# Two buffers for the split queries and keys in the first and fourth attention, and the wait for a batch's transfers moved to the sync engine

**Trace summary.** The page is one execution under the profiler, slowest core; times in us unless marked ns, Lnnn a source line. Parts: engine busy times, 40 slices in busy tenths (PEclk is TensorE's granted clock), DMA queues, the critical chain, the costliest instruction groups (busy, mean ns, idle before and its releaser), DMA issues. The chain is left out here.

```text
span 3399.2 us, 64276 instructions
## 1 busy us (share of the span) xinstructions
PE 2593.2 (76%) x19163; PEld 1688.3 (50%) x19188; DVE 2044.0 (60%) x5334; ACT 1321.0 (39%) x2884; POOL 911.5 (27%) x1025
## 2 busy tenths in 40 slices
PE   4888524316878888686958987688879988986999
PEld 3666324214655656535945554566544443444444
DVE  5777672127877888432247776677555566845555
ACT  1556301002655655432416665256532232134221
POOL 2322106852333333254522322334200010001000
PEclk6999666555999999797968997699879988986999
DMA  3333302344333332023421110333200004400000
GB/s 75 51 50 41 134 38 51 50 80 52 50 48 48 47 46 36 33 100 105 144 78 24 25 23 12 42 48 50 49 2 1 0 6 99 99 7 30 1 0 25
DMA packets 154485, 161.36 MB, mean 47 GB/s; under 512 B 30280, under 2 KB 126416, under 8 KB 149712
## 3 DMA queue, kind: packets, MB, share of 16 engines
q1 hardware_dynamic: 127664, 134.21, 20.7%
q0 software_dynamic: 25376, 21.83, 3.2%
q10 hardware_dynamic: 1152, 1.61, 0.1%
HBM read 52.94 MB, written 28.69 MB: 24 GB/s over the span
## 5 line engine op out<-in xcount | busy, mean ns | idle before, releaser
L569 ACT ACTIVATE a1PR<-bank 128x384 f32<-128x384 f32 x512 | 242.6, 492 | 148.3 <-PE bank L626 145.3
L792 DVE TENSOR_REDUCE a1NM<-bank 128x3 f32<-128x384 f32 x512 | 262.9, 548 | 35.2 <-PE bank L608 33.3
L795 DVE TENSOR_REDUCE a2NMQ<-bank 128x2 f32<-128x512 f32 x256 | 168.2, 685 | 64.6 <-PE bank L612 64.4
L569 ACT ACTIVATE a2PR<-bank 128x512 f32<-128x512 f32 x256 | 149.7, 596 | 95.4 <-PE bank L630 93.4
L792 DVE TENSOR_REDUCE a4NM<-bank 128x3 f32<-128x384 f32 x256 | 136.4, 552 | 57.0 <-PE bank L608 55.3
L792 DVE TENSOR_REDUCE a0NM<-bank 128x3 f32<-128x384 f32 x256 | 137.4, 553 | 53.9 <-PE bank L608 51.3
L624 PE MATMUL bank<-a1QH,a1KH 128*128 128x128 bf16 x512 | 116.2, 228 | 57.9 <-ACT a1PR L569 42.1
L569 ACT ACTIVATE a4PR<-bank 128x384 f32<-128x384 f32 x256 | 121.4, 490 | 88.1 <-PE bank L626 87.1
L569 ACT ACTIVATE a0PR<-bank 128x384 f32<-128x384 f32 x256 | 120.1, 489 | 73.0 <-PE bank L626 72.3
L1369 ACT ACTIVATE f2eSG<-bank 128x512 f32<-128x512 f32 x96 | 57.3, 597 | 192.9 <-PE bank L1316 179.7
L1369 ACT ACTIVATE f3eSG<-bank 128x512 f32<-128x512 f32 x88 | 52.6, 597 | 188.6 <-PE bank L1316 188.6
(11 more groups left out here) (644 smaller groups left out, 7885.5 us busy)
## 6 DMA issues: line engine op xcount, KB each, us to landing
lVB<-lV SPq DMA_DIRECT2D x64, 256.0 KB
yWT<-in_w SPq DMA_DIRECT2D x40, 256.0 KB, 3.1
a1QH<-a1SPL SPq DMA_DIRECT2D x96, 64.0 KB
a1KH<-a1SPL SPq DMA_DIRECT2D x96, 64.0 KB
a1QH<-a1QH SPq DMA_DIRECT2D x96, 64.0 KB
a1KH<-a1KH SPq DMA_DIRECT2D x96, 64.0 KB
rows_by_slot<-uZB SPq DMA_DIRECT2D x5, 1040.0 KB
yXG<-rows_by_slot SPq DMA_DIRECT2D x40, 130.0 KB, 3.3
```

What stands on the lines that cost most here:

```text
L569: nc.scalar.activation(PR[:, h % 8, :], bank[2 + h % 2][:, 0:NC], ACT.Exp, scale=SCALE)\
L792: v.tensor_reduce(NM3[:, h, :], S_BANK[h % 3][:, 0:NC].rearrange("p (n k) -> p n k", n=3), AX, ALU.max, negate=True).then_inc(s_used.sem, 1)
L795: v.tensor_reduce(NMQ[:, :, h], S_BANK[h % 3][:, 0:NC].rearrange("p (n k) -> p n k", n=2), AX, ALU.max, negate=True).then_inc(s_used.sem, 1)
```

**Old kernel.**

| what | value |
|---|---|
| time, median of 3 | 3390.85 us |
| profiled execution: its own time, its span | 3401.01 us, 3399.2 us |
| mean granted TensorE clock | 0.848 |
| a0 phase, 60 to 300 us: PE, DVE, ACT, POOL busy | 198.4, 175.8, 134.7, 75.9 us of 240 |
| a4 phase, 2150 to 2390 us: PE, DVE, ACT, POOL busy | 204.9, 179.5, 132.0, 96.0 us of 240 |
| DMA share in the two stretches | 0.37, 0.37 |

**Computes.**

```python
h = _layernorm(x, axis=-1) * (1 + ca) + sa
x = x + ga * _L0_attn_ref(h, w_qkv, w_out, bandha_gate)     # a0
...
scores = jnp.einsum('bhqd,bhkd->bhqk', q, k) / jnp.sqrt(jnp.float32(HEAD_DIM))   # a4, q and k rotated
scores = jnp.where(causal, scores, -jnp.inf)
attn = jax.nn.softmax(scores, axis=-1)
out = jnp.einsum('bhqk,bhkd->bhqd', attn, v)
return out.transpose(0, 2, 1, 3).reshape(B, S, D) @ wo
```

**Change tried.** SPL gets a second place where LEAD is even, in a0 and a4 (batch b uses place b mod 2); in a1 and a2 it keeps one, and nothing changes there. ScalarE's high cast waits for the transfers of batch b - 2 rather than b - 1. The sync engine now waits for `parts_sent` of batch b - 1 before it starts the transfers of batch b.

```diff
-        SPL = sb("SPL", [P, R, 3, 2, T], BF16)
+        SPLS = 2 if LEAD % 2 == 0 else 1
+        SPL = sb("SPL", [P, SPLS, R, 3, 2, T], BF16)
...
                         after(sp, st_ready, b - LEAD)
+                        if SPLS == 2:
+                            after(sp, parts_sent[r], b - 1)
...
-                            sp.dma_start(QH[group(first_q[a]), j, heads, :], SPL[:, r, a, 0, :]).then_inc(sent.sem, 16)
-                            sp.dma_start(KH[group(first_k[a]), j, kheads, :], SPL[0:KR, r, a, 1, :]).then_inc(sent.sem, 16)
+                            sp.dma_start(QH[group(first_q[a]), j, heads, :], SPL[:, j % SPLS, r, a, 0, :]).then_inc(sent.sem, 16)
+                            sp.dma_start(KH[group(first_k[a]), j, kheads, :], SPL[0:KR, j % SPLS, r, a, 1, :]).then_inc(sent.sem, 16)
...
                                 after(act, f_ready, b, None if rope else r + 1)
-                                after(act, parts_sent[r], b - 1)
-                                nc.scalar.copy(SPL[:, r, 0, :, :], QKF[:, :, :]).then_inc(hi_ready.sem, 1)
+                                after(act, parts_sent[r], b - SPLS)
+                                nc.scalar.copy(SPL[:, (m + LEAD - 1) % SPLS, r, 0, :, :], QKF[:, :, :]).then_inc(hi_ready.sem, 1)
...
```

More of the change, by code:

```diff
@@ L495, in step @@
                                 after(pool, lo_ready, b, r)
-                                nc.gpsimd.tensor_tensor(RES[:, :, :], QKF[:, :, :], SPL[:, r, 0, :, :], ALU.subtract)\
+                                nc.gpsimd.tensor_tensor(RES[:, :, :], QKF[:, :, :], SPL[:, (m + LEAD - 1) % SPLS, r, 0, :, :], ALU.subtract)\
                                     .then_inc(res_ready.sem, 1)
                                 after(pool, mid_ready, b, r + 1)
-                                nc.gpsimd.tensor_tensor(SPL[:, r, 2, :, :], RES[:, :, :], SPL[:, r, 1, :, :], ALU.subtract)\
+                                nc.gpsimd.tensor_tensor(SPL[:, (m + LEAD - 1) % SPLS, r, 2, :, :], RES[:, :, :], SPL[:, (m + LEAD - 1) % SPLS, r, 1, :, :], ALU.subtract)\
                                     .then_inc(lo_ready.sem, 1)
@@ L554, in step @@
                                 after(act, f_ready, b, None if rope else r + 1)
-                                after(act, parts_sent[r], b - 1)
-                                nc.scalar.copy(SPL[:, r, 0, :, :], QKF[:, :, :]).then_inc(hi_ready.sem, 1)
+                                after(act, parts_sent[r], b - SPLS)
+                                nc.scalar.copy(SPL[:, (m + LEAD - 1) % SPLS, r, 0, :, :], QKF[:, :, :]).then_inc(hi_ready.sem, 1)
                             if h == L_SPLIT[r] + 2:
                                 after(act, res_ready, b, r + 1)
-                                nc.scalar.copy(SPL[:, r, 1, :, :], RES[:, :, :]).then_inc(mid_ready.sem, 1)
+                                nc.scalar.copy(SPL[:, (m + LEAD - 1) % SPLS, r, 1, :, :], RES[:, :, :]).then_inc(mid_ready.sem, 1)
                     if has(-1, t):
```

**Estimate beforehand.** The prediction took a ring through the transfers to bound a0: 3390.85 - 13.7 (0.65 us in each of 13 + 8 batches) - 4 (some 2 us per phase) = 3373 us, with 3355 to 3387 to hold it 8 times in 10.

**After the run.** Run time stayed within half a per cent, down by 0.42%.

| | before | after |
|---|---|---|
| time, median of 8 executions each | 3392.64 us | 3380.93 us |
| ratio, 95% interval | | 0.9958 [0.9941, 0.9976] |
| profiled execution: time, span | 3401.01, 3399.2 us | 3393.0, 3391.2 us |
| first to last batch's first transfer, a0 | 254.7 us | 243.3 us |
| the same, a4 | 257.9 us | 255.4 us |

The ratio is a gain of 14.2 us (8.1 to 20.0 us) of 3392.64; the two medians lie 11.7 us apart, a little nearer than the ratio says. The two phases are 11.4 and 2.5 us shorter in the traces. They are measured from the first start of the ZR transfers, which head each batch's transfers, to that of the sixteenth batch. The rest of the kernel is the same code; a2, unchanged too, took 4.9 us longer in the trace after (285.5 against 280.6 us), so one trace alone can't carry differences of this size.

What follows compares the result with a forecast made beforehand.

Steps and rivals of the forecast that it cites:

- The ring is the limit: In a0, transfers bound the turns of 17.2 and 16.15 us; the sync engine now waits for the same transfers.
- ScalarE's waits for the transfers: In a0 28.7 us and in a4 18.7 us; not won in full, the stall moves to TensorE.
- The first attention's share: In a0, 0.65 us saved in each of 13 batches gated by the transfers, plus some 2 us from slots and turns.
- 2 us of slack: In each phase, TensorE's later need of the transfers, with unequal turns evened out, should give some 2 us.
- The fourth attention's share: In a4, 0.65 us saved in each of 8 batches gated by the transfers, plus some 2 us from slots and turns.
- the count of batches that the transfers gate: In a4, 8 batches where ScalarE waits for the transfers, 0.65 us each; the other half waits for rotated queries and keys.
- The way to a slower time: Stall in TensorE's order holds back transposed scores and products with V, about 3400 us; chance 0.06 for slower by over 0.2%.

**Why the prediction held in a0 and was too high in a4.**

The change made the kernel 14.2 us faster (8.1 to 20.0), by the ratio 0.9958 of its time to the one before, with an interval clear of no change; 17.7 us were forecast, which lies in the interval.

**The main cause.** In the first attention the time of a batch, a turn, is set by a ring: the sync engine starts the 14 transfers of a batch, the last one lands about 4 us after the last start, and only then may the next batch's first transfer start. Before the change ScalarE's cast into the single buffer stood inside this ring, as it waited for the landing and the transfers waited for it. The second buffer takes it out. The median turn of the ring went from 16.59 and 16.42 us (two traces without the change there) to 15.98 and 15.76 us (two with it), 0.64 us per batch on average, against 0.62 us for the cast and 0.03 for its hand-over. That this is the cause was tested: with one more small transfer of 0.58 us put into the ring, and all the rest of the change kept, the kernel took 3397.99 us, 1.0003 (0.9987 to 1.0019) of the kernel before.

**The ring is the limit and the sync engine's new wait keeps it.** Forecast, and right in the first attention. After the change the sync engine waits there for the landing in 15 turns of 15, 53.0 us in all. With this wait taken away too, and one semaphore for even and one for odd batches, the kernel got 26 us faster than before instead of 14, and the first attention took 233.6 us instead of 243.3.

**ScalarE's waits for the transfers, 47.4 us in both phases, are not won, as TensorE needs the same transfers.** Right. In the first attention ScalarE's idle time ahead of the cast fell by 23.5 us, while its waits for TensorE's transposed scores grew by 11.9 us. TensorE had waited 14.6 us for ScalarE's exponentials and 1.6 for the transfers before; after, it waited 0.2 and 8.8 us. In the kernel with the added transfer ScalarE was as free, TensorE waited 14.9 us for the transfers, and nothing was gained.

**The first attention's share: 0.65 us in 13 batches and 2 us of slack, 10.5 us.** Right as a sum: by the traces 9.9 us, and the change made there alone gave 12.9 us (7.5 to 18.7). Its terms are not borne out one by one, and there is some luck in it. The sync engine waited for the landing in all 15 turns and not in 13, and 15 times the measured 0.64 us is 9.6 us, which leaves next to nothing for the 2 us of slack. No run shows the slack on its own.

**The fourth attention's share: 0.65 us in 8 batches and 2 us of slack, 7.2 us.** Too high: 2.4 us by the traces, what the cast is worth in about four turns. The step that failed is the count of batches that the transfers gate, and the slack shows here no more than in the first attention. The count was taken from ScalarE's idle time of 18.7 us before the cast, which the profile put down to a transfer, in 8 batches. The profile names only what came last of several things awaited, by its own times. In the kernel with the ring opened no transfer of the batch before is waited for, and ScalarE still idles 33.7 us there, for GpSimd's rotated queries and keys; before the change it was 19.8 + 18.7 = 38.5 us. So only 4.8 us of it were the transfers' own. Of the turns in the middle of that phase, the 6th, 7th, 9th, 11th and 12th took 16.74, 17.00, 16.76, 16.76 and 16.52 us before and the same within 0.02 us after, and within 0.12 us with the ring opened; the 8th got longer, from 22.0 to 22.8 us. So it was not the ring that set these, and the gain came from other turns, most of them nearer the ends. A wait for the landing is no proof of a limit either: the sync engine waited for it in 12 turns of the fourth attention after the change, and opening the ring brought nothing there (256.0 against 255.4 us). What sets these turns was not isolated.

**The way to a slower time**, that a stall in TensorE's order costs more than one in ScalarE's, did not come about. ScalarE's stall had held TensorE up as well, through the exponentials. Of the 16.2 us that TensorE waited for them or for the transfers in the first attention before, 9.0 us were left after.

**What to carry to other kernels.**

When a buffer is doubled but the transfers themselves still wait for those before them, the gain is not the stall that disappears from the engine; it is the work that leaves the ring, times the turns in which the ring is the limit. To find it, write down the ring (last landing, next batch's first start, its last landing) and see which instructions stand in it. Of an idle time with two causes, only the part by which one is later than the other can be won: look at when the second input was ready, not at the name beside the wait. And a wait that stands in most turns may still cost nothing, as in the fourth attention here; what it costs shows when it is taken out. The remedy that goes further is to let two batches be in flight, each counting on a semaphore of its own: it brought another 12 us here, 9.7 of them in the first attention by the traces.

**What the runs showed of the hardware.**

Starting one more transfer that does nothing useful (16 rows of 512 bytes) took the sync engine 0.54 us, 0.58 us with the gap behind it. Added to the changed kernel in each of the 32 batches of the two phases, it took the kernel from 0.9958 to 1.0003 of the time before, some 15 us. By 32 times 0.58 it would be 18.6 us, an estimate for the case that every batch pays for it. In the traces the first attention got 7.8 us longer by it (16 batches) and the fourth 3.5 us, so only the first paid for nearly every one.

From the end of the last start to the moment the next instruction was released some 4 us passed, 3.9 to 4.4 us in three turns of the first attention (217.50 to 221.94 us before, 209.85 to 213.89 and 225.91 to 229.78 after); the last transfers of a batch carry 64 KB each. The Trainium skill (DMA: Bandwidth & Descriptors, Anatomy of one DMA) gives a transfer started by GpSimd 2.0 us and its bytes over 436 GB/s. For 64 KB that would be 2.2 us, an estimate from that page, and for another issuing engine than the one here; with several transfers under way these traces show about twice that, and the measured number decides.
